# Key blocks of 118 instead of 128, and a later place for two weight pieces

### Which function is being tuned?

```python
kv_input = jnp.concatenate([xn, ln], axis=1)      # 77 + 512 rows of 128
kv = kv_input @ Wkv + bkv
k, v = jnp.split(kv, 2, axis=-1)
...
q = q * DH ** (-0.5)
sim = jnp.einsum('bhid,bhjd->bhij', q, k)          # b 2, h 8, i 512, j 589
attn = jax.nn.softmax(sim, axis=-1)
out = jnp.einsum('bhij,bhjd->bhid', attn, v)
out = out.transpose(0, 2, 1, 3).reshape(b, -1, INNER)
return out @ Wo + bo
...
out = _swiglu(xf, sWg, sWu, sWd)
for e in range(NUM_EXPERTS):
    out = out + w[:, e:e + 1] * _swiglu(xf, Wg[e], Wu[e], Wd[e])
```

### Which lines change?

The 589 keys are cut into five blocks of 118 (the last of 117) instead of four of 128 and one of 77. The buffers for the DMA's turning keep blocks of 128 columns, with ten columns of zeros that GpSimd writes once; the passes over the weights cover 590 elements instead of 640. TensorE's turned block now has 117 keys. The loop over units has three rounds of two instead of four, so ten units stand written out. The seventh weight piece follows in unit 6 (counted from 0); the last two move behind the first hidden halves of the dense stage, and TensorE waits for them before its first down product.

```diff
--- before.py
+++ after.py
@@ -22,7 +22,9 @@
 TILES = BATCH * QT
 KEYS = SEQ + CTX
 KT = QT + 1
-PADDED = KT * P
+KB = 118
+REST = KEYS - QT * KB
+PADDED = KT * KB
 HI_POOL, HI_ACT = (0, 1, 2), [3]
 
 UNITS = BATCH * HEADS
@@ -59,7 +61,7 @@
 
 W_GATE, W_UP, W_DOWN = 0, BRANCHES * INTER, 2 * BRANCHES * INTER
 W_ALL = 3 * BRANCHES * INTER
-PEELED = 8
+PEELED = 10
 PAIRS = (UNITS - PEELED) // 2
 WARM_UP = 13
 HELPED = 5
@@ -141,7 +143,7 @@
 
         halves = sb("halves", [P, 2, QT, KT, 2, P], F16)
         pt = sb("pt", [P, 2, 2 * QT, SEQ], F16)
-        pt_c = sb("pt_c", [CTX, 2, 2, SEQ], F16)
+        pt_c = sb("pt_c", [REST, 2, 2, SEQ], F16)
         ident_h = sb("ident_h", [P, P], F16)
         wo = pt[:, 1, :, :].rearrange("p k q -> p (k q)")[:, 0:2 * INNER].bitcast(F32).rearrange("p (h o) -> p h o", o=P)
 
@@ -264,6 +266,7 @@
             pool.affine_select(out=ident[:, :], in_=ident[:, :], compare_op=ALU.not_equal, fill=1.0, base=0,
                                pattern=[[-1, P]], channel_multiplier=1).then_inc(pool_step, 1)
             pool.wait_ge(pool_step, 3)
+            pool.memset(halves[:, :, :, :, :, KB:].rearrange("q p t k a c -> q (p t k a) c"), 0.0)
             pool.tensor_copy(ident_h[:, :], ident[:, :]).then_inc(consts, 1)
 
             steps = [3]
@@ -296,7 +299,7 @@
                 if u > 1:
                     pool.wait_ge(landed[p][t], u // 2 * 16)
                     pool.wait_ge(ctx_turned, u - 1)
-                pool.tensor_scalar(halves[:, p, t, :, 0, :], probs[:, p, t, :, :], scaled[:, p * QT + t:p * QT + t + 1], 1.0,
+                pool.tensor_scalar(halves[:, p, t, :, 0, 0:KB], probs[:, p, t, :, :], scaled[:, p * QT + t:p * QT + t + 1], 1.0,
                                    ALU.mult, ALU.mult).then_inc(hi_pool, 1)
 
             def ln_factors(b):
@@ -441,14 +444,14 @@
                 if not isinstance(u, int) or u > 1:
                     act.wait_ge(landed[p][t], pair_of(u) * 16)
                     act.wait_ge(ctx_turned, u - 1)
-                act.activation(halves[:, p, t, :, 0, :], probs[:, p, t, :, :], ACT.Copy,
+                act.activation(halves[:, p, t, :, 0, 0:KB], probs[:, p, t, :, :], ACT.Copy,
                                scale=scaled[:, p * QT + t:p * QT + t + 1]).then_inc(hi_act, 1)
 
             def keep_context(u, p):
 
                 act.wait_ge(ctx_turned, u + 1)
                 act.wait_ge(weighed, u * QT)
-                act.activation(pt_c[:, p, :, :].rearrange("k a q -> k (a q)"), ps_t[0][0:CTX, :].bitcast(F16),
+                act.activation(pt_c[:, p, :, :].rearrange("k a q -> k (a q)"), ps_t[0][0:REST, :].bitcast(F16),
                                ACT.Copy).then_inc(ctx_kept, 1)
 
             def weights_high(c):
@@ -496,12 +499,12 @@
                 for s in range(2):
                     for c in range(PREP):
                         values_high(b * (2 * QT) + (QUERY_JOBS + s * PREP + c),
-                                    b * (KT * INNER) + ((s * PREP + c) // 2 * INNER + c % 2 * SEQ), P, c)
+                                    b * (KT * INNER) + ((s * PREP + c) // 2 * INNER + c % 2 * SEQ), KB, c)
                         if (s, c) in ((0, 2), (1, 2)):
                             exponentials(0, b * 2 + s, 0)
             for n in range(MEDIA_JOBS):
                 at = (n // 2 * KT + QT) * INNER + n % 2 * SEQ
-                values_high(QUERY_JOBS + TOKEN_JOBS + n, at, CTX, n)
+                values_high(QUERY_JOBS + TOKEN_JOBS + n, at, REST, n)
             for t in range(QT):
                 exponentials(1, t, 1)
                 if t == 1:
@@ -514,15 +517,12 @@
             act.wait_ge(act_step, 1)
             act.activation(o_bias[:, 1:2], o_bias[:, 0:1], ACT.Copy, scale=tanh_g[:, 0:1]).then_inc(act_step, 1)
             act.wait_ge(ld_ffn, 16)
-            def last_weights_and_output(b):
-                weights_high(W_CHUNKS - 1)
-                output(b)
-
             with act.Fori(0, PAIRS) as j:
                 for c in range(2):
                     turn(j * 2 + c, c, lambda _: weights_high(j * 2 + c))
             for u in range(UNITS - PEELED, UNITS - 2):
-                turn(u, u % 2, {UNITS - PEELED: last_weights_and_output, UNITS - 4: ffn_input}.get(u))
+                turn(u, u % 2, {UNITS - PEELED: lambda _: weights_high(W_CHUNKS - 3), UNITS - 8: output,
+                                UNITS - 4: ffn_input}.get(u))
             turn(UNITS - 2, 0, ahead=False)
 
             def silu_gate(u, p, i):
@@ -544,7 +544,9 @@
             silu_gate(0, 0, 1)
             hidden_high(0, 0, 0)
             hidden_high(0, 0, 1)
+            weights_high(W_CHUNKS - 2)
             keep_context(UNITS - 1, 1)
+            weights_high(W_CHUNKS - 1)
             output(1)
             for u in range(1, HELPED):
                 hidden(u, u % 2)
@@ -677,8 +679,8 @@
 
                 done, order = (hi_pool, HI_POOL) if t in HI_POOL else (hi_act, HI_ACT)
                 dve.wait_ge(done, u * len(order) + order.index(t) + 1)
-                dve.scalar_tensor_tensor(halves[:, p, t, :, 1, :], probs[:, p, t, :, :], scaled[:, p * QT + t:p * QT + t + 1],
-                                         halves[:, p, t, :, 0, :], ALU.mult, ALU.subtract).then_inc(lo_done, 1)
+                dve.scalar_tensor_tensor(halves[:, p, t, :, 1, 0:KB], probs[:, p, t, :, :], scaled[:, p * QT + t:p * QT + t + 1],
+                                         halves[:, p, t, :, 0, 0:KB], ALU.mult, ALU.subtract).then_inc(lo_done, 1)
 
             def weights_low(c):
 
@@ -717,10 +719,10 @@
                     row_maximum(0, t, 0, s)
                     for c in range(PREP):
                         values_low(b * (2 * QT) + (QUERY_JOBS + s * PREP + c),
-                                   b * (KT * INNER) + ((s * PREP + c) // 2 * INNER + c % 2 * SEQ), P, c)
+                                   b * (KT * INNER) + ((s * PREP + c) // 2 * INNER + c % 2 * SEQ), KB, c)
             for n in range(MEDIA_JOBS):
                 at = (n // 2 * KT + QT) * INNER + n % 2 * SEQ
-                values_low(QUERY_JOBS + TOKEN_JOBS + n, at, CTX, n)
+                values_low(QUERY_JOBS + TOKEN_JOBS + n, at, REST, n)
 
             row_recip(0, 0)
             for t in range(QT):
@@ -806,7 +808,9 @@
                 sorted_logits(0)
                 expert_columns(0)
 
-            turn(UNITS - 8, 0, after(lambda: weights_low(W_CHUNKS - 1)))
+            turn(UNITS - 10, 0, after(lambda: weights_low(W_CHUNKS - 3)))
+            turn(UNITS - 9, 1, lambda s: None)
+            turn(UNITS - 8, 0, lambda s: None)
             def first_residual(s):
                 if s > 0:
                     (None, lambda: residual(0), lambda: ffn_stats(0, 0), lambda: ffn_stats(0, 1))[s]()
@@ -856,6 +860,8 @@
             gated(0, 0, 1)
             hidden_low(0, 0, 0)
             hidden_low(0, 0, 1)
+            weights_low(W_CHUNKS - 2)
+            weights_low(W_CHUNKS - 1)
             gated(1, 1, 0)
             residual(1)
             gated(1, 1, 1)
@@ -1010,7 +1016,7 @@
                 for t in range(QT):
                     for a in range(2):
                         at = a * SEQ + t * P
-                        last = pe.transpose(dst[0:CTX, at:at + P], halves[:, p, t, QT, a, 0:CTX], ident_h[:, :])
+                        last = pe.transpose(dst[0:REST, at:at + P], halves[:, p, t, QT, a, 0:REST], ident_h[:, :])
                 last.then_inc(ctx_turned, 1)
 
             def weigh(u, p, t):
@@ -1030,10 +1036,10 @@
                     v = bass.ds(v_at, P)
                     if t < QT:
                         q = slice(t * P, (t + 1) * P)
-                        last = split_product(ps_o[:, bass.ds(dst_at, P)], (v_hi[:, v], v_lo[:, v]),
-                                             (pt[:, p, 2 * k, q], pt[:, p, 2 * k + 1, q]), start=False, stop=False)
+                        last = split_product(ps_o[:, bass.ds(dst_at, P)], (v_hi[0:KB, v], v_lo[0:KB, v]),
+                                             (pt[0:KB, p, 2 * k, q], pt[0:KB, p, 2 * k + 1, q]), start=False, stop=False)
                     else:
-                        last = split_product(ps_o[:, bass.ds(dst_at, SEQ)], (v_hi[0:CTX, v], v_lo[0:CTX, v]),
+                        last = split_product(ps_o[:, bass.ds(dst_at, SEQ)], (v_hi[0:REST, v], v_lo[0:REST, v]),
                                              (pt_c[:, p, 0, :], pt_c[:, p, 1, :]), start=False, stop=False)
                 return last
 
@@ -1061,9 +1067,9 @@
                 for s in range(2):
                     scores(0, b * 2 + s, s, False)
                     for c in range(PREP):
-                        values(b * (2 * QT) + (QUERY_JOBS + s * PREP + c), b * KEYS + (s * PREP + c) // 2 * P, P, c % 2, c)
+                        values(b * (2 * QT) + (QUERY_JOBS + s * PREP + c), b * KEYS + (s * PREP + c) // 2 * KB, KB, c % 2, c)
             for n in range(MEDIA_JOBS):
```

(7 more changed lines are left out.)

### Where does the old version spend its time?

How to read it: one execution, slowest core, us unless ns; L and a number is a source line. 1 busy time by engine, 2 the same in 40 slices (tenths; PEclk the granted TensorE clock), 3 DMA queues, 4 the chain that set the end, 5 groups by cost and what they waited for, 6 DMA issues and landing times.

```text
span 246.3 us, 6603 instructions
## 1 busy us (share of the span) xinstructions
PE 231.8 (94%) x2212; PEld 152.9 (62%) x2212; DVE 216.9 (88%) x504; ACT 162.5 (66%) x305; POOL 93.3 (38%) x120
## 2 busy tenths in 40 slices
PE   7999999999999999999989899879999999999992
PEld 2845344656777677767757577637757566656562
DVE  2589999999999999999999988982989998878786
ACT  2489799476977777887847776554675655665651
POOL 6500000430444432344429433098665931131310
PEclk9799999999999999999999999999999999999998
DMA  6980000075566676666595559743000000100001
GB/s 225 422 368 3 1 1 0 3 170 128 130 141 145 139 170 140 141 145 134 132 170 128 132 114 144 159 100 85 4 0 3 0 0 0 45 0 0 0 1 43
DMA packets 71546, 23.81 MB, mean 97 GB/s; under 512 B 67758, under 2 KB 71015, under 8 KB 71399
## 3 DMA queue, kind: packets, MB, share of 16 engines
q1 hardware_dynamic: 71328, 23.47, 39.2%
q10 hardware_dynamic: 199, 0.09, 0.1%
HBM read 6.26 MB, written 0.52 MB: 28 GB/s over the span
## 4 chain that ended last, share of the span: by engine, by line
DVE 47%; PE 24%; issue 18%; ACT 6%; POOL 2%; DVEq 2%; ACTq 0%; POOLq 0%
DVE halves L680 15%; DVE w_att L665 11%; DVE x_tok L846 6%; DVE v_lo L823 5%; ACT g_hi L535 4%; PE ps_s L909 3%; PE ps_s L911 2%; PE ps_s L910 2%; PE ps_t L916 2%; POOL halves L299 2%; DVE w_s L688 2%; PE ps_o L909 2%; PE ps_t L909 2%; PE ps_t L911 2%; PE ps_t L910 2%
## 5 line engine op out<-in xcount | busy, mean ns | idle before, releaser
L299 POOL TENSOR_SCALAR halves<-w_att,scaled 128x640 f16<-128x640 f32 x48 | 45.0, 954 | 101.2 <-DVE scaled L674 101.2
L437 ACT ACTIVATE w_att<-w_att,shift 128x589 f32<-128x589 f32 (+1 forms) x64 | 49.9, 781 | 31.4 <-DVE w_att L665 31.3
L680 DVE SCALAR_TENSOR_TENSOR halves<-w_att,scaled,halves 128x640 f16<-128x640 f32 x64 | 58.6, 936 | 1.2 <-POOL halves L299 1.2
L665 DVE TENSOR_SCALAR_CACHE_REDUCE w_att<-ps_s 128x589 f32<-128x589 f32 (+1 forms) x64 | 48.3, 765 | 2.7 <-PE ps_s L911 2.7
L909 PE MATMUL ps_o<-pt,v_hi 128*128 128x128 f16 x256 | 47.6, 220 | 3.0 <-DMA pt<-halves 3.0
L910 PE MATMUL ps_o<-pt,v_hi 128*128 128x128 f16 x256 | 47.3, 219 | 0.0
L911 PE MATMUL ps_o<-pt,v_lo 128*128 128x128 f16 x256 | 47.3, 219 | 0.0
L909 PE MATMUL ps_s<-kv_hi,g_hi 128*128 (+2 forms) x128 | 37.0, 290 | 0.8 <-DVE w_att L665 0.8
L910 PE MATMUL ps_s<-kv_lo,g_hi 128*128 (+2 forms) x128 | 36.9, 289 | 0.0
L530 ACT ACTIVATE v_hi<-ps_s 128x512 f32<-128x512 f32 x36 | 21.5, 598 | 21.9 <-PE ps_s L911 21.8
L911 PE MATMUL ps_s<-kv_hi,g_lo 128*128 (+2 forms) x128 | 31.1, 289 | 0.0
(11 more groups left out here) (168 smaller groups left out, 492.3 us busy)
## 6 DMA issues: line engine op xcount, KB each, us to landing
w_s<-in_w_ffn SPq DMA_DIRECT2D x1, 3456.0 KB, 15.5
pt<-halves SPq DMA_TRANSPOSE x64, 2.8
x_tok<-in_x SPq DMA_DIRECT2D x2, 256.0 KB, 5.1
w_att<-in_wk_t SPq DMA_DIRECT2D x1, 512.0 KB, 5.0
w_att<-in_wq_t SPq DMA_DIRECT2D x1, 512.0 KB, 5.9
w_att<-in_wv_t SPq DMA_DIRECT2D x1, 512.0 KB, 7.0
pt<-in_L_xattn_Wo SPq DMA_DIRECT2D x1, 512.0 KB, 7.9
out<-x_tok SPq DMA_DIRECT2D x1, 256.0 KB, 2.3
```

The lines of the kernel that those rows point to most:

```text
L299: pool.tensor_scalar(halves[:, p, t, :, 0, :], probs[:, p, t, :, :], scaled[:, p * QT + t:p * QT + t + 1], 1.0, ALU.mult, ALU.mult).then_i ...
L437: act.activation(e, e, ACT.Exp, scale=-1.0, bias=shift[:, c], accum_out=denom[:, c]).then_inc(exp_done, 1)
L665: dve.tensor_scalar(w_att[:, bass.ds((p * QT + t) * PADDED, KEYS)], ps_s[bank][:, 0:KEYS], -EXP_SCALE, None, ALU.mult, ALU.min, accum_out= ...
L680: dve.scalar_tensor_tensor(halves[:, p, t, :, 1, :], probs[:, p, t, :, :], scaled[:, p * QT + t:p * QT + t + 1], halves[:, p, t, :, 0, :], ...
```

### How long did it take before?

| | before |
|---|---|
| median of 3 runs | 248.11 us |
| profiled execution, its time | 248.11 us |
| its span | 246.3 us |
| VectorE (DVE) busy | 216.9 us (88%) |
| TensorE (PE) busy | 231.8 us (94%) |
| ScalarE (ACT) busy | 162.5 us (66%) |
| GpSimd (POOL) busy | 93.3 us (38%) |
| chain that ended last | DVE 47%, PE 24%, issue 18%, ACT 6% |

### Faster or slower?

Run time went up by 1.9%.

The changed kernel takes 252.3 us (252.09 to 252.8, 4 runs) beside 248.17 us before (245.98 to 248.46). The ratio is 1.0189, 95% interval 1.0128 to 1.0249. In the experiments a few executions fell into a slower state; the ratios leave them out, the medians keep them.

A forecast was written before the change was run, and what follows sets the result against it. VectorE was taken to set the attention loop's pace, busy 7.27 of 7.30 us a head, with TensorE's floor at about 6.9. Sum: 248.1 - 2.9 (shorter passes) - 0.7 (two weight pieces) = 244.5 us, range 242.3 to 247.0.

The forecast's parts named there:

- the DMA turning keeps its cost: Attention loop: the transposes, products and context copy keep their shape in the dimension that costs; no added time counted.
- moving two weight pieces costs nothing: Dense stage: the pieces fall into VectorE's 4.87 us wait before 172.69, ScalarE's halves fit around its context copy; about nothing.
- the shorter passes: Attention's low halves, 640 to 590 elements: 3.2 to 4 us over sixteen heads, counted as 2.9 us after TensorE's share.
- 50 to 70 ns forecast: VectorE's low half in attention: its 907 ns should fall by this much, four a head giving 0.2 to 0.25 us.
- TensorE's need at 6.9 us a unit: Attention loop: TensorE's estimated work per head of 7.30 us, leaving room for 0.35 us a head and no more.
- The 0.7 us counted for the two units that are free of a weight piece: Two heads lose VectorE weight pieces of 0.946 us, then meet TensorE's floor: about 0.35 us gained each.
- The way to the other side: Pieces' hand-over delays last attention output, first down product and second sequence's routing by 2 us or more: 249.5 us.

### Why was the prediction wrong?

I predicted 244.5 us, within 242.3 to 247.0. The kernel took 252.3 us.

**The step that failed: the DMA turning keeps its cost.** I held that the transposes keep their shape and therefore cost what they did. Their shape stayed, but the shorter weight buffer moved the buffer that they read from a multiple of 256 bytes to 192 beyond one. The packets and bytes are the same, but landing went from 2.8 to 3.3 us; TensorE then waited for turned blocks (6.2 us in all instead of 3.0) and VectorE for scores (10.2 us instead of 2.7), and a unit of the loop took 7.7 us instead of 7.3. This is the main cause of the slow-down: with 64 unused bytes put ahead of that buffer the changed kernel took 248.57 us instead of 252.3, and the same 64 bytes in the kernel before, where they spoil the place, made it 255.62 instead of 248.11 us. With only the written buffer and those behind it moved back, landing stayed at 3.3 us, so it is the side read. The Trainium skill, "DMA: Bandwidth & Descriptors", section "How a descriptor splits into AXI transactions", says that a transaction must start from a 256-byte aligned address, so that a misaligned descriptor fetches bytes that it doesn't use. The trace agrees in direction (2.8 against 3.3 us); no run here tells 256 from 128 as the boundary.

**The second step that failed: moving two weight pieces costs nothing.** The hand-over between ScalarE and VectorE shows no cost, as forecast: with the pieces in their old units and only ten units written out instead of eight the kernel took 250.73 us, and with the pieces moved as well 251.01, the same within the spread. What I left out of the sum was the code itself. Ten written units cost 2.4 us (250.73 against 248.3 us, ratio 1.0135, interval 1.0066 to 1.0205). With the pieces moved, a block of instructions arrives at 158.6 us; the two turnings issued from 158 to 160 us land after 4.1 us instead of 2.8; TensorE waits 2.09 us; and its granted clock is then 0.60 and 0.54 over 4 us. The changed kernel shows the same near 164 us: a wait of 1.54 us, and a clock of 0.55 and 0.60.

That the place of the code matters is shown: 48 short products in the warm-up instead of 6 long ones, with attention untouched, made the kernel before 251.01 instead of 248.35 us. That the one wait of 2.09 us is the whole 2.4 us is not: with the same new warm-up in the kernel of ten written units that wait went and the time stayed, at 251.32 us, while three turnings in the loop now landed after 5.0 us. The Trainium skill, "Runtime: NRT & Kernel Launch", section "Instruction fetch mechanics", calls the cost of crossing a 16 KiB boundary of the instructions mostly hidden. The turnings that land late beside such blocks and the 2.7 us of the new warm-up speak against that here.

**The term that was too large: the shorter passes.** I counted 2.9 us for them. VectorE's low half fell from 907 to 841 ns, inside the 50 to 70 ns forecast. But with aligned buffers and nothing else changed the kernel took 246.11 us beside 248.3 us, 2.2 us less (interval 1.1 to 2.7, from the ratio 0.9922). I had put TensorE's need at 6.9 us a unit. There it sets the pace at about 7.2 us: a unit of the loop takes 7.15 us instead of 7.27, so less than half of the 0.26 us that VectorE's four low halves give back is used. The 0.7 us counted for the two units that are free of a weight piece didn't show.

**The way to the other side** that I named, the weight pieces' hand-over pushing the last attention output, was not the one that came.

The sum in ratios: 0.9922 (the shorter passes) times 1.0120 (the pieces moved, with ten written units) gives 1.0041, beside 1.0046 measured for the whole change with its buffers in place; the misplaced buffers take that to 1.0189.

### What carries over to other kernels?

When a change alters a buffer's size, work out where every buffer behind it lands. In both kernels here the turning was faster with its source on a multiple of 256 bytes; a few unused bytes decided 3.5 us in the changed kernel, more than the 2.2 us that the shorter passes won. Where a DMA is on or near the chain, its landing time belongs in the prediction beside the engines' passes, and each experiment on such a kernel should hold the layout fixed. When the busiest engine gets shorter passes, the next one's need per unit caps the gain, so measure it rather than add it up: here 7.2 us and not 6.9. Written-out loop rounds are not free: two more units, written out instead of looped, cost 2.4 us here. Their instructions come by the same DMA engines as the turnings, and what a block of them costs seems to depend on whether TensorE is short of turned blocks when it arrives; that is argued from the traces and not shown by a run.

### What was not expected of the hardware?

- A turning of the same packets lands after 2.8 us from a multiple of 256 bytes, and after 3.3 us from 64 bytes beyond one (255.62 against 248.11 us for the whole kernel) or 192 (252.3 against 248.57).
- One block of instructions of 0.02 MB and late turnings go together: 3.6, 4.1 and 5.0 us to landing in three kernels, where 2.8 is usual. The pause between two turnings, usually about 0.5 us, was 1.4 us in one of them.
- A TensorE stretch with 0.68 us of work in 2 us was followed by a granted clock of 0.60 and 0.54, one with 0.49 us by 0.55 and 0.60. The length of one wait doesn't tell: behind a wait of 1.54 us the clock fell, and behind one of 1.75 us, in the kernel before with the new warm-up, it stayed at 1.00.
